# A second folded pair of steps in each round, added by accumulating transfers on the GpSimd queue

## The chip, the cores and the metric

The kernel runs on one core of one Trainium2 chip. The metric is the device time of one execution in microseconds. TensorE (PE) multiplies matrices into PSUM, ScalarE (ACT) and VectorE (DVE) work elementwise, GpSimd (POOL) and SyncE (SP) here mostly set things up and issue transfers; all of them run side by side and wait for one another on semaphores.

## What is computed

For each of 2048 samples of 40 feature vectors of 64 numbers, all 780 pairs of features are multiplied elementwise, each product goes through a layer of 64 units with relu and then a score, the scores of a sample go through a softmax, and the weighted sum of the products goes through a last linear map.

```python
# x: (2048, 40, 64); ROW, COL: the 780 pairs of features
p = x[:, ROW, :]
q = x[:, COL, :]
inner = p * q
h = jax.nn.relu(jnp.einsum('bpe,he->bph', inner, W1) + b1)
logits = jnp.einsum('bph,oh->bpo', h, W2) + b2
attn = jax.nn.softmax(logits, axis=1)
pooled = jnp.sum(inner * attn, axis=1)
y = pooled @ Wl.T + bl
```

## The kernel before

Two samples, one in the upper and one in the lower 64 partitions, make a duo, and two duos make a step: 512 steps, in 16 rounds of 32. Eight steps share a chunk of loaded inputs.

For each step, VectorE writes the products of all pairs into `inner` (line 664, line 657 for the last shift), four steps at a time and up to 16 steps ahead. TensorE runs the first layer on them (`first_layer`, line 446) in two halves, each a group of eight matmuls into one of three PSUM buffers called `slot`. ScalarE adds the bias, applies relu and writes the half into `hidden` (line 543), one of `RING` = 6 buffers, each 128 x 1560; that frees the slot. Once both halves are there, TensorE multiplies them by the scoring weights into `logit_bank` (`score`, line 473), again a group of eight matmuls. This score stands one step behind: behind the layer of step s comes the score of step s-1. Once per chunk a Gram matrix of the inputs is formed in between (line 409), copied by ScalarE (line 528) and stored by SyncE's transfers; at a round's end the Gram matrices of the round are loaded again for the weighted sums (`gram`, line 307).

A folded pair saves one score. For steps t and t+1 the layer's weights are scaled by the absolute values of the scoring weights (`w1_sized`, line 427), and the units are laid out so that one buffer has the units of one kind for both steps and the other those of the other kind. Then the two buffers, the first multiplied by a sign per partition, can be added, and one score with `sign_window` takes the place of two. `fold_hidden` (line 704) does this with one VectorE instruction at line 708, which multiplies by the sign and adds. There is one such pair in each round but the first, at step 16 of the round (`FOLD_AT`); VectorE's program has the fold ahead of its work for step t+8 (`FOLD_ADD_AT`), and TensorE's has the pair's score behind step t+5 (`FOLD_SCORE_AT`). `SCORE_GAPS` names a step of a round behind which no score is issued.

The order of work is written out by hand: every engine has one program, made at build time, and waits on semaphores in that order. A relu of step s waits for the score of step s-`RING`, since it writes the same buffer. VectorE stands still at three kinds of place: for its input chunk, for the logits of a round (line 693), and at the fold for ScalarE's relu of step t+1. GpSimd prepares constants at the start and has nothing to do behind that.

Of the kernel before, what the change touches and what calls it, by code (L numbers as in the profile page):

```python
# [6 lines left out]
ALU = mybir.AluOpType  # L7
# [12 lines left out]
def pair_attention_kernel(nc, x, w1, b1, w2, b2, wl, bl, y):  # L20
# [29 lines left out]
    SINGLE_STEPS = 4  # L50
    PAIR_STEPS = 32

    RING = 6
    INNER_RING = 16
    XT_RING = 3
    SCALED_RING = 2
# [6 lines left out]
    QUAD = 32  # L63
# [7 lines left out]
    with ExitStack() as ctx:  # L71
        def sb(name, shape, dt=F32):
            return ctx.enter_context(nc.sbuf_tensor(name, shape, dt))
# [4 lines left out]
        def sem(name):  # L78
            return ctx.enter_context(nc.semaphore(name))
# [14 lines left out]
        columns = sb("columns", [P, 4 * QUAD])  # L94
# [12 lines left out]
        gram = sb("gram", [P, STEP_DUOS * SPAN * FIELDS])  # L107
        hidden = [sb(f"hidden{s}", [P, STEP]) for s in range(RING)]
        logits = sb("logits", [P, PAIRS])
# [31 lines left out]
        vectors_ready = sem("vectors_ready")  # L141
        columns_ready = sem("columns_ready")
        windows_ready = sem("windows_ready")
        hidden_folded = sem("hidden_folded")
        b1_ready = sem("b1_ready")
        wl_ready = sem("wl_ready")
        w2_ready = sem("w2_ready")
# [7 lines left out]
        slots_emptied = sem("slots_emptied")  # L155
# [44 lines left out]
            return inner_counts[s, half]  # L200


        FOLD_AT = [16]
        FOLD_ROUND = 1
        FOLD_ADD_AT = 8
        FOLD_SCORE_AT = 5
        folded = [r * ROUND_STEPS + at for r in range(FOLD_ROUND, ROUNDS) for at in FOLD_AT]
        fold_of = {t + part: (t, part) for t in folded for part in range(2)}
        SCORE_GAPS = (13,)
        plain = [s for s in range(STEPS) if s not in fold_of]  # L210
        scores_between, scores_behind, scored = {}, {}, []
        for s in range(STEPS + 1):
# [3 lines left out]
            scores_behind[s] = []  # L216
            if s and not round_begins and not (s >= FOLD_ROUND * ROUND_STEPS and s % ROUND_STEPS in SCORE_GAPS):
                scores_behind[s] += [plain.pop(0)] if plain[0] < s else []
            if s - FOLD_SCORE_AT in folded:
                scores_behind[s].append(s - FOLD_SCORE_AT)  # L220
            scored += scores_between.get(s, []) + scores_behind[s]
        assert not plain and scored[-1] == STEPS - 1

        def scored_to(s):
            return scored.index(fold_of[s][0] if s in fold_of else s) + 1
# [23 lines left out]
        def count_to(*what):  # L249

            return place[what] + 1

        def banks_of(*what):
            return slot[place[what] % SLOTS]
# [85 lines left out]
        def _(pool):  # L340
# [43 lines left out]
            for quadrant in range(P // QUAD):  # L384
# [3 lines left out]
                nc.gpsimd.tensor_copy(sign_window[rows, at:at + 1], columns[rows, 3 * QUAD:3 * QUAD + 1]).then_inc(  # L388
                    windows_ready, 1)

        @block.tensor
        def _(pe):
            def wait_for_slot(*what):
# [57 lines left out]

            def score(s):
                if s in fold_of:
                    pe.wait_ge(hidden_folded, folded.index(s) + 1)
                    window = sign_window
                else:
                    pe.wait_ge(slots_emptied, count_to("layer", s, 1))
                    window = w2_window
                if s == 0:
                    pe.wait_ge(w2_ready, 1)  # L460
                if s == STEPS - 1:
                    pe.wait_ge(last_relu, 1)
                k = s % ROUND_STEPS
                if k == 0 and s:
                    pe.wait_ge(logits_kept, s // ROUND_STEPS)
                first = ROUND_STEPS - 1 - k
                for half in range(2):
                    for ab in range(2):
                        g = 2 * half + ab
                        at = half * PAIRS + ab * HALF  # L470
                        for j in range(STEP_DUOS):
                            rows = slice(j * TILE, (j + 1) * TILE)
                            last = nc.tensor.matmul(  # L473
                                logit_bank[g * QUAD:(g + 1) * QUAD, j * BANK:j * BANK + HALF],
                                window[rows, first:first + QUAD], hidden[s % RING][rows, at:at + HALF],
                                start=(k == 0), stop=(k == ROUND_STEPS - 1), tile_position=(j * TILE, g * QUAD))
                last.then_inc(steps_scored, 1)
# [45 lines left out]
        def _(act):  # L523
# [8 lines left out]
            def relu(s, half):  # L532
                if half == 0 and s >= RING:
                    act.wait_ge(steps_scored, scored_to(s - RING))
                if s == folded[0] and half == 0:
                    act.wait_ge(columns_ready, 1)
                bias = columns[:, (s - fold_of[s][0]) * QUAD:][:, 0:1] if s in fold_of else b1_col[:, 0:1]
                act.wait_ge(slots_filled, count_to("layer", s, half))
                if (s, half) == (STEPS - 1, 1):
                    nc.scalar.activation(hidden[s % RING][:, PAIRS:PAIRS + HALF], banks_of("layer", s, half)[:, 0:HALF],  # L540
                                         ACT.Relu, bias=b1_col[:, 0:1]).then_inc(slots_emptied, 1)
                    return
                nc.scalar.activation(  # L543
                    hidden[s % RING][:, half * PAIRS:(half + 1) * PAIRS].rearrange("p (a n) -> p a n", a=2),
                    banks_of("layer", s, half)[:, :].rearrange("p (a n) -> p a n", a=2)[:, :, 0:HALF],
                    ACT.Relu, bias=bias).then_inc(slots_emptied, 1)
# [78 lines left out]
        def _(dve):  # L625
# [75 lines left out]
                dve.wait_ge(vectors_ready, 1)  # L701
                nc.vector.transpose(columns[:, :], vectors[:, :]).then_inc(columns_ready, 1)

            def fold_hidden(t):
                if t == folded[0]:
                    dve.wait_ge(columns_ready, 1)
                dve.wait_ge(slots_emptied, count_to("layer", t + 1, 1))
                nc.vector.scalar_tensor_tensor(  # L708
                    out=hidden[t % RING][:, :], in0=hidden[t % RING][:, :], scalar=columns[:, 2 * QUAD:2 * QUAD + 1],
                    in1=hidden[(t + 1) % RING][:, :], op0=ALU.mult, op1=ALU.add).then_inc(hidden_folded, 1)  # L710

            def keep_max(r):
                nc.vector.tensor_scalar(stats[:, 0:STEP_DUOS, r], exp_bias[:, :], -1.0, b2_col[:, 0:1],
# [47 lines left out]
            for rows in (slice(0, HIDDEN), slice(HIDDEN, P)):  # L761
                nc.vector.transpose(w1_turned[rows, :], w1_rows[0:HIDDEN, :]).then_inc(w1_ready, 1)
            for s in range(STEPS):
                if s - FOLD_ADD_AT in folded:
                    fold_hidden(s - FOLD_ADD_AT)
                if s in group_at:
                    products(s, group_at[s])
                if s == 12:
                    turn_vectors()
                if s == 0:  # L770
                    turn(0, FIRST_BLOCKS, BLOCKS)
                if s in turn_after:
                    turn(turn_after[s], 0, BLOCKS)
                if s in spread_after:
                    extend(spread_after[s], 0, CHUNK_DUOS)
                    scale_rows(spread_after[s])
                r, after = s // ROUND_STEPS - 1, s % ROUND_STEPS
                if r >= 0:
                    if after == MAX_AT:
                        softmax_of_round(r)  # L780
                    for j in range(STEP_DUOS):
                        if after == SUMS_AT[j]:
                            sums_of_round(r, j)
# [51 lines left out]
```

## Time and profile before

| | us |
|---|---|
| median of 3 runs | 1079.37 (1079.04 to 1079.52) |
| the profiled execution | 1078.68 |
| its span, from the first to the last instruction | 1076.9 |
| TensorE matmuls busy | 1068.5 |
| VectorE busy | 1032.9 |
| ScalarE busy | 945.6 |
| GpSimd busy | 17.4 |

The busy shares are 99, 96, 88 and 2% of the span. The clock that TensorE was granted was 0.997 of full speed. The chain that ended last, followed back from the last instruction, lies on TensorE for 96% and on VectorE for 3%. The transfers are small beside that: SyncE's queue took 24.9% of the time of the 16 DMA engines.

### The profile page before, as it was taken

Reading aid. Unit: us, or ns where it says so; the run is one execution under the profiler, and the core shown is the slowest. Engines: PE = TensorE matmul, PEld = TensorE weight load, DVE = VectorE, ACT = ScalarE, POOL = GpSimd, SP = SyncE. Lnnn points to the kernel's source line nnn. Section 1 sums busy time; section 2 is a strip of 40 time slices with the busy share of each in tenths; the row PEclk is TensorE's granted clock in tenths of the full one; section 3 lists DMA queues with packets and bytes.
Section 4 is the critical chain, followed back from the end, with each engine's and each line's share of the span. In section 5 each row is a group of like instructions: output and inputs, shape, how many; then the busy total and the mean of one; then the engine's idle time right before and its main releaser. Section 6 shows DMA issues by size and latency. Waiting matters only on the chain.

```text
span 1076.9 us, 61911 instructions
## 1 busy us (share of the span) xinstructions
PE 1068.5 (99%) x28470; PEld 527.8 (49%) x28470; DVE 1032.9 (96%) x791; ACT 945.6 (88%) x1188; POOL 17.4 (2%) x25
## 2 busy tenths in 40 slices
PE   9999999999999999999999999999999999999997
PEld 4544444444444544445445544455444444554455
DVE  8999999999999999999999999999999999999993
ACT  6889898898988989889898998989889898898986
POOL 5100000000000000000000000000000000000000
PEclk9999999999999999999999999999999999999998
DMA  4231312313213222132222322223231322313201
GB/s 63 43 71 29 70 30 37 74 31 67 44 27 70 36 63 42 29 68 44 56 40 32 66 43 61 37 33 67 40 67 31 69 34 37 74 27 70 31 13 39
DMA packets 304448, 51.28 MB, mean 48 GB/s; under 512 B 300096, under 2 KB 300096, under 8 KB 304192
## 3 DMA queue, kind: packets, MB, share of 16 engines
q1 hardware_dynamic: 302688, 47.16, 24.9%
q8 instruction: 226, 3.70, 1.4%
q10 hardware_dynamic: 1504, 0.17, 0.1%
q14 instruction: 30, 0.25, 0.1%
HBM read 34.16 MB, written 13.12 MB: 44 GB/s over the span
## 4 chain that ended last, share of the span: by engine, by line
PE 96%; DVE 3%; ACT 0%; issue 0%; POOL 0%; POOLq 0%; ACTq 0%; DVEq 0%
PE slot L446 58%; PE logit_bank L473 29%; PE slot L409 4%; PE slot L427 4%; DVE inner L664 2%; PE logit_bank L482 0%; ACT hidden L543 0%; PE slot L510 0%; DVE xt L637 0%; DVE weighted L738 0%; DVE inner L657 0%; DVE x_scaled L653 0%; ACT weight L562 0%; DVE xt L645 0%; DVE exp_bias L728 0%
## 5 line engine op out<-in xcount | busy, mean ns | idle before, releaser
L543 ACT ACTIVATE hidden<-slot,b_col 128x780 f32<-128x780 f32 x963 | 821.1, 910 | 92.1 <-PE slot L446 91.7
L664 DVE TENSOR_TENSOR inner<-xt 128x3040 f32<-128x3040 f32 (+2 forms) x276 | 849.4, 3080 | 0.8 <-ACT xt L578 0.3
L446 PE MATMUL slot<-inner,w_turned 64*32 64x390 f32 x15424 | 737.9, 488 | 0.5 <-DVE inner L664 0.4
L446 PEld LDWEIGHTS slot<-inner,w_turned 64*32 64x32 f32 x15424 | 298.5, 107 | 310.7 <-issue 253.4
L473 PE MATMUL logit_bank<-hidden,w_window 64*32 64x390 f32 x7712 | 420.4, 487 | 0.2 <-ACT hidden L540 0.2
L473 PEld LDWEIGHTS logit_bank<-hidden,w_window 64*32 64x32 f32 x7712 | 152.0, 105 | 165.5 <-ACT hidden L543 69.3
L409 PEld LDWEIGHTS slot<-xt,x_scaled 64*40 64x40 f32 x4096 | 45.8, 117 | 41.7 <-issue 40.8
L528 ACT COPY gram_rows<-slot 128x640 f32<-128x640 f32 x64 | 44.3, 693 | 19.2 <-PE slot L409 18.9
L543 ACT ACTIVATE hidden<-slot,columns 128x780 f32<-128x780 f32 x60 | 51.4, 907 | 7.6 <-PE slot L427 7.6
L637 DVE STREAM_TRANSPOSE xt<-x_rows 128x640 f32<-128x640 f32 (+1 forms) x65 | 53.7, 827 | 2.5 <-DMA x_rows<-in_r_x 2.5
L409 PE MATMUL slot<-xt,x_scaled 64*40 64x40 f32 x4096 | 53.6, 205 | 0.7 <-issue 0.4
L427 PE MATMUL slot<-inner,w_sized 64*32 64x390 f32 x960 | 46.3, 487 | 0.0
L657 DVE TENSOR_TENSOR inner<-xt 128x160 f32<-128x160 f32 (+1 forms) x136 | 41.8, 307 | 0.0
L708 DVE SCALAR_TENSOR_TENSOR hidden<-hidden,columns 128x1560 f32<-128x1560 f32 x15 | 27.6, 1843 | 13.3 <-ACT hidden L543 13.3
L653 DVE TENSOR_SCALAR x_scaled<-xt,wl_col 128x640 f32<-128x640 f32 x63 | 34.4, 547 | 0.0
L427 PEld LDWEIGHTS slot<-inner,w_sized 64*32 64x32 f32 x960 | 21.4, 107 | 17.9 <-issue 4.4
L738 DVE SCALAR_TENSOR_TENSOR weighted<-weight,gram 128x380 f32<-128x380 f32 x32 | 28.0, 874 | 0.0
L693 DVE TENSOR_REDUCE exp_bias<-logits 128x2 f32<-128x780 f32 x15 | 14.5, 964 | 9.1 <-ACT logits L550 9.1
L645 DVE COPY xt<-xt 128x320 f32<-128x320 f32 (+1 forms) x64 | 20.5, 320 | 0.6
L562 ACT ACTIVATE weight<-logits,exp_bias 128x390 f32<-128x390 f32 x30 | 18.6, 620 | 0.0
L473 PE MATMUL logit_bank<-hidden,sign_window 64*32 64x390 f32 x240 | 13.0, 487 | 0.0
L720 DVE TENSOR_SCALAR hidden<-slot,b_col 128x390 f32<-128x390 f32 x1 | 0.6, 623 | 12.5 <-PE slot L446 12.5
(56 smaller groups left out, 80.9 us busy)
## 6 DMA issues: line engine op xcount, KB each, us to landing
x_rows<-in_r_x SPq DMA_DIRECT2D x252, 80.0 KB, 2.4
gram<-gram_dram SPq DMA_DIRECT2D x32, 400.0 KB, 3.7
gram_dram<-gram_rows SPq DMA_DIRECT2D x512, 12.5 KB
gram_dram<-gram_rows SPq DMA_DIRECT2D x256, 25.0 KB
x_rows<-in_r_x ACTq DMA_DIRECT2D x2, 60.0 KB, 2.2
x_rows<-in_r_x SPq DMA_DIRECT2D x2, 60.0 KB, 2.8
x_rows<-in_r_x SPq DMA_DIRECT2D x2, 20.0 KB, 1.7
x_rows<-in_r_x ACTq DMA_DIRECT2D x2, 20.0 KB, 2.1
```

The costliest lines, as they stand in the source:

```text
L409: last = nc.tensor.matmul(banks_of("gram", n)[j * TILE:j * TILE + FIELDS, at:at + FIELDS], x_scaled[n % SCALED_RING][rows, duo * FIELDS:(d ...
L427: last = nc.tensor.matmul(banks[to:to + QUAD, ab * BANK:ab * BANK + HALF], w1_sized[rows, part * QUAD:(part + 1) * QUAD], inner[rows, at:a ...
L446: last = nc.tensor.matmul(banks[to:to + QUAD, ab * BANK:ab * BANK + HALF], w1_turned[rows, part * QUAD:(part + 1) * QUAD], inner[rows, at: ...
L473: last = nc.tensor.matmul(logit_bank[g * QUAD:(g + 1) * QUAD, j * BANK:j * BANK + HALF], window[rows, first:first + QUAD], hidden[s % RING ...
L528: nc.scalar.copy(gram_rows[n % 2][:, :, :, :].rearrange("p a m n -> p a (m n)"), banks_of("gram", n)[:, :].rearrange("p (a n) -> p a n", a ...
L543: nc.scalar.activation(hidden[s % RING][:, half * PAIRS:(half + 1) * PAIRS].rearrange("p (a n) -> p a n", a=2), banks_of("layer", s, half) ...
L637: nc.vector.transpose(whole[:, duos, 0:FIELDS], x_rows[n % 2][:, first * BLOCK:last * BLOCK].rearrange("p (d f) -> p d f", f=FIELDS)).then ...
L653: nc.vector.tensor_scalar(x_scaled[n % SCALED_RING][:, :].rearrange("p (d f) -> p d f", f=FIELDS), whole[:, :, 0:FIELDS], wl_col[:, 0:1], ...
L657: nc.vector.tensor_tensor(window_view(inner, to + SHIFTS * SPAN, [[PAIRS, duos], [HALF, 2], [1, LAST]]), window_view(fields, at, [[EXT, du ...
L664: nc.vector.tensor_tensor(window_view(inner, to + half * HALF, [[PAIRS, duos], [SPAN, SHIFTS], [1, SPAN]]), window_view(fields, at + half ...
L708: nc.vector.scalar_tensor_tensor(out=hidden[t % RING][:, :], in0=hidden[t % RING][:, :], scalar=columns[:, 2 * QUAD:2 * QUAD + 1], in1=hid ...
L738: nc.vector.scalar_tensor_tensor(out=weighted[:, 0:main].rearrange("p (d i) -> p d i", i=SPAN), in0=weight[:, of:of + main].rearrange("p ( ...
```

## The change

Each round but the first now has two folded pairs, at its steps 12 and 20. The addition is no longer VectorE's: `sign_hidden` multiplies the buffer of step t by the sign in place, ahead of VectorE's work for step t+8, as soon as ScalarE's relu of step t is done. GpSimd then waits for that and for the relu of step t+1, and issues a transfer that reads the buffer of step t+1 and adds it into that of step t. The pair's score waits for the transfer and stands behind step t+7. `hidden` has eight buffers. No score is issued behind steps 12 and 20 of a round; since the score stream has then caught up, there is none behind 14 and 22 either.

```diff
-    RING = 6
+    RING = 8
...
-        hidden_folded = sem("hidden_folded")
+        hidden_signed = sem("hidden_signed")
+        pair_added = [sem(f"pair_added{s}") for s in range(2)]
...
-        FOLD_AT = [16]
+        FOLD_AT = [12, 20]
         FOLD_ROUND = 1
-        FOLD_ADD_AT = 8
-        FOLD_SCORE_AT = 5
+        FOLD_SIGN_AT = 8
+        FOLD_SCORE_AT = 7
...
-        SCORE_GAPS = (13,)
+        SCORE_GAPS = (12, 20)
...
+            for n, t in enumerate(folded):
+                pool.wait_ge(hidden_signed, n + 1)
+                pool.wait_ge(slots_emptied, count_to("layer", t + 1, 1))
+                pool.dma_start(hidden[t % RING][:, :], hidden[(t + 1) % RING][:, :], accum_op=ALU.add).then_inc(
+                    pair_added[n % 2], 16)
...
-                    pe.wait_ge(hidden_folded, folded.index(s) + 1)
+                    n = folded.index(s)
+                    pe.wait_ge(pair_added[n % 2], 16 * (n // 2 + 1))
                     window = sign_window
...
-            def fold_hidden(t):
+            def sign_hidden(t):
                 if t == folded[0]:
                     dve.wait_ge(columns_ready, 1)
-                dve.wait_ge(slots_emptied, count_to("layer", t + 1, 1))
-                nc.vector.scalar_tensor_tensor(
-                    out=hidden[t % RING][:, :], in0=hidden[t % RING][:, :], scalar=columns[:, 2 * QUAD:2 * QUAD + 1],
-                    in1=hidden[(t + 1) % RING][:, :], op0=ALU.mult, op1=ALU.add).then_inc(hidden_folded, 1)
+                dve.wait_ge(slots_emptied, count_to("layer", t, 1))
+                nc.vector.tensor_scalar(hidden[t % RING][:, :], hidden[t % RING][:, :],
+                                        columns[:, 2 * QUAD:2 * QUAD + 1], None, ALU.mult).then_inc(hidden_signed, 1)
...
-                if s - FOLD_ADD_AT in folded:
-                    fold_hidden(s - FOLD_ADD_AT)
+                if s - FOLD_SIGN_AT in folded:
+                    sign_hidden(s - FOLD_SIGN_AT)
```

On TensorE, steps 12 to 15 of the first round with folds read as follows before (L446 is the first layer, L473 the score, L409 the Gram matrix; the digit behind `slot` or `hidden` is the buffer):

```order
L446 MATMUL slot2<-inner,w1_turned 32x390 x8
L446 MATMUL slot0<-inner,w1_turned 32x390 x8
L473 MATMUL logit_bank<-hidden1,w2_window 32x390 x8
...
L446 MATMUL slot0<-inner,w1_turned 32x390 x8
L446 MATMUL slot1<-inner,w1_turned 32x390 x8
L409 MATMUL slot2<-xt0,x_scaled0 40x40 x32
L446 MATMUL slot0<-inner,w1_turned 32x390 x8
L446 MATMUL slot1<-inner,w1_turned 32x390 x8
L473 MATMUL logit_bank<-hidden2,w2_window 32x390 x8
L446 MATMUL slot2<-inner,w1_turned 32x390 x8
L446 MATMUL slot0<-inner,w1_turned 32x390 x8
L473 MATMUL logit_bank<-hidden3,w2_window 32x390 x8
```

And in the changed kernel, where line 434 is the folded layer, 453 the plain one, 481 the score and 416 the Gram matrix:

```order
L434 MATMUL slot1<-inner,w1_sized 32x390 x8
L434 MATMUL slot2<-inner,w1_sized 32x390 x8
L434 MATMUL slot0<-inner,w1_sized 32x390 x8
L434 MATMUL slot1<-inner,w1_sized 32x390 x8
L481 MATMUL logit_bank<-hidden3,w2_window 32x390 x8
L416 MATMUL slot2<-xt0,x_scaled0 40x40 x32
L453 MATMUL slot0<-inner,w1_turned 32x390 x8
L453 MATMUL slot1<-inner,w1_turned 32x390 x8
L453 MATMUL slot2<-inner,w1_turned 32x390 x8
L453 MATMUL slot0<-inner,w1_turned 32x390 x8
L481 MATMUL logit_bank<-hidden6,w2_window 32x390 x8
```

The score that stood between two layers moved behind the second one, so the layer's groups now stand in runs of four, first for steps 12 and 13, then for 14 and 15.

On VectorE, the fold of that round stood here before, ahead of the products for step 24 (L664 and L657 are products, L645 and L653 prepare the next chunk):

```order
L664 TENSOR_TENSOR inner<-xt0 128x8x380
L657 TENSOR_TENSOR inner<-xt0 128x16x10
L664 TENSOR_TENSOR inner<-xt0 128x8x380
L645 COPY xt1<-xt1 128x16x20
L653 TENSOR_SCALAR x_scaled1<-xt1,wl_col 128x640
L708 SCALAR_TENSOR_TENSOR hidden0<-hidden0,columns,hidden1 128x1560
L664 TENSOR_TENSOR inner<-xt1 128x8x380
```

In the changed kernel the same stretch, from the transpose ahead of step 20 to the products for step 28, is:

```order
L645 STREAM_TRANSPOSE xt1<-x_rows1 128x16x40
L716 TENSOR_SCALAR hidden4<-hidden4,columns 128x1560
L672 TENSOR_TENSOR inner<-xt0 128x8x380
L665 TENSOR_TENSOR inner<-xt0 128x16x10
L672 TENSOR_TENSOR inner<-xt0 128x8x380
L653 COPY xt1<-xt1 128x16x20
L661 TENSOR_SCALAR x_scaled1<-xt1,wl_col 128x640
...
L645 STREAM_TRANSPOSE xt2<-x_rows0 128x16x40
L716 TENSOR_SCALAR hidden4<-hidden4,columns 128x1560
L672 TENSOR_TENSOR inner<-xt1 128x8x380
```

The one instruction with two inputs became two with one input, the first four steps earlier and the second four steps later than the fold was.

## Rows read from the trace of the kernel before

**Rows 1.** The page's table of busy times: us, share of the span, instructions.

```profile
PE 1068.5 (99%) x28470; PEld 527.8 (49%) x28470; DVE 1032.9 (96%) x791; ACT 945.6 (88%) x1188; POOL 17.4 (2%) x25
```

**Rows 2.** Chain of waits, whole span, step 1 of two rounds: start, length, engine, line.

```profile
77.26 1.97 PE slot L446 x48
...
143.43 1.97 PE slot L446 x48
```

**Rows 3.** Chain of waits, the first round with a fold, pieces of steps 6 to 19.

```profile
87.85 1.47 PE slot L446 x32
...
99.81 1.31 PE slot L446 x32
101.12 0.66 PE logit_bank L473 x16
...
103.09 0.76 PE slot L409 x64
103.85 1.50 PE slot L446 x32
...
111.90 2.75 PE slot L446 x64
114.66 0.71 PE logit_bank L473 x16
```

**Rows 4.** Timeline, steps 18 and 19 of that round: start, length, engine, line.

```profile
111.67 2.99 PE L446 MATMUL slot<-inner,w_turned 64*32 64x390 f32 x64
112.71 0.91 ACT L543 ACTIVATE hidden<-slot,b_col 128x780 f32<-128x780 f32 x1 [0.25 <-PE slot L446]
112.71 3.31 ACT L543 ACTIVATE hidden<-slot,b_col 128x780 f32<-128x780 f32 x4 [0.25 <-PE slot L446]
113.77 0.89 PE L446 MATMUL slot<-inner,w_turned 64*32 64x390 f32 x16
114.47 0.89 PE L473 MATMUL logit_bank<-hidden,w_window 64*32 64x390 f32 x16
```

**Rows 5.** Timeline of VectorE, from step 20 of that round to the next fold.

```profile
107.81 3.28 DVE L664 TENSOR_TENSOR inner<-xt 128x3040 f32<-128x3040 f32 x1
...
115.18 1.84 DVE L708 SCALAR_TENSOR_TENSOR hidden<-hidden,columns 128x1560 f32<-128x1560 f32 x1
116.93 3.32 DVE L664 TENSOR_TENSOR inner<-xt 128x3040 f32<-128x3040 f32 x1
...
179.46 1.84 DVE L708 SCALAR_TENSOR_TENSOR hidden<-hidden,columns 128x1560 f32<-128x1560 f32 x1
```

**Rows 6.** Groups by line, shapes apart: count, busy us, mean ns, idle before, releaser.

```profile
L653 DVE TENSOR_SCALAR x_scaled<-xt,wl_col 128x640 f32<-128x640 f32 x63 | 34.4, 547 | 0.0
L708 DVE SCALAR_TENSOR_TENSOR hidden<-hidden,columns 128x1560 f32<-128x1560 f32 x15 | 27.6, 1843 | 13.3 <-ACT hidden L543 13.3
...
L713 DVE TENSOR_SCALAR stats<-exp_bias,b_col 128x2 f32<-128x2 f32 x16 | 3.7, 229 | 0.6
```

**Rows 7.** Timeline, step 12's layer in two rounds, and VectorE at step 20.

```profile
99.60 1.52 PE L446 MATMUL slot<-inner,w_turned 64*32 64x390 f32 x32
...
364.29 1.52 PE L446 MATMUL slot<-inner,w_turned 64*32 64x390 f32 x32
...
368.74 3.28 DVE L664 TENSOR_TENSOR inner<-xt 128x3040 f32<-128x3040 f32 x1
```

**Rows 8.** Transfers (KB, us to landing); stretches: busy times, clock, DMA share, GB/s.

```profile
x_rows<-in_r_x SPq DMA_DIRECT2D x252, 80.0 KB, 2.4
gram<-gram_dram SPq DMA_DIRECT2D x32, 400.0 KB, 3.7
...
out_y<-y_out SPq DMA_DIRECT2D x1, 8.0 KB, 1.4
...
327.00:330.00 3.00, 3.00 (x80) 1.39 (x72) 3.00 (x3) 2.54 (x4) 0.00 (x0) 1.00 0.99 297
369.90:380.10 10.20, 10.20 (x256) 5.06 (x248) 9.22 (x7) 9.18 (x12) 0.00 (x0) 1.00 0.36 55
```

## The prediction

> **What bounds the kernel now.** I read the page's table of busy times first, then the chain of waits for one round, then the timeline of the engines around the places that the change touches. TensorE is busy for 1068.5 of 1076.9 us [rows 1], and the chain repeats one pattern per round of 32 steps: 66.17 us from one round's first piece to the next [rows 2]. Inside a round nearly every piece of the chain is TensorE's. A step is 1.31 us of first layer (two groups of eight matmuls, 0.655 each) and 0.66 of scoring (one group); a Gram step adds 0.76 and lengthens the layer behind it to 1.47 or 1.50 [rows 3]. So time is won only by taking groups off TensorE, and only as far as nothing else holds it.
>
> One place shows what else can hold it. Where a step has no score behind it, four layer groups stand in a row: the piece is 2.75 us, not 4 x 0.655 = 2.62, and the score behind it 0.71, not 0.66 [rows 3]. The timeline says why [rows 4]. The first of the four starts at 111.67; ScalarE's relu of it runs from 112.71 for 0.91 us to 113.62; the fourth group, which needs that PSUM slot, starts at 113.77 instead of 111.67 + 3 x 0.655 = 113.64. The relus then follow at 0.80 us, and the score at 114.47 starts just behind the second one (112.71 + 0.80 + 0.91). Three slots turn over in about 2.11 us, and TensorE alone would need 1.97.
>
> VectorE is the second limit. From the fold in the first folding round to that in the next, neither of which waited, it took 179.46 - 115.18 = 64.28 us [rows 5], against TensorE's 66.17: it gains 1.9 us a round until the fold has to wait for ScalarE (13.3 us over the 15 folds [rows 6]).
>
> **The change, part by part.** (1) *Fifteen more folded pairs.* Each takes away one score group: 15 x 0.655 = 9.8 us off TensorE.
>
> (2) *New gaps.* There is now no score behind steps 12, 14, 20 and 22 of a round (before: 13, 18, and 13 was followed by a Gram matrix, which hides it). That makes two runs of four per pair: steps 12-13, and, behind a score and a Gram matrix, 14-15. By the slot cycle read above each costs 2.11 - 1.97 = 0.145, and the second also 0.04 for its score, which needs the relu of step 14. The score behind the first run belongs to step 11 and is ready. Per pair 0.33, for 30 pairs 9.9 us. Removed with the old order are one run of four a round (0.13 + 0.05) and 0.03 at step 13 (1.50 against 1.47): 15 x 0.21 = 3.1 us. So TensorE gains 9.8 - 9.9 + 3.1 = **3.1 us**, a fifth of a microsecond a round and not 0.66. Bounds: with one run of four per pair (4.4 us in place of 9.9) the gain is 8.6; with a second run that loses 0.35 us (it lies directly behind the 0.16 that a Gram matrix costs) it is a loss of 3.2. I take the slot cycle, since it is read off the same engines.
>
> (3) *VectorE.* The fold of 1.84 us [rows 6] goes; its place in VectorE's order is 1.75 us (115.18 to 116.93 [rows 5]). Two sign multiplications come. The trace has that instruction at 2 elements (229 ns) and at 640 (547 ns) [rows 6], 0.50 ns an element, so 1560 elements take about 1.0 us; the upper bound is the fold's own 1.84. VectorE's round becomes 64.28 - 1.75 + 2.0 = 64.5 us, still under TensorE's 66.0, and its cost is nothing. At the upper bound it is 66.2, and VectorE sets the pace by 0.2 us a round.
>
> (4) *The adding transfer* carries 128 x 1560 x 4 bytes = 0.80 MB, and TensorE's scoring of the pair waits for it. GpSimd's queue holds nothing but these 30 transfers after its start, so only the next transfer stands behind a waiting one. How much time is there? From the end of step t's layer to the wanted score lie step t+1 with its run (1.31 + 0.145), a score (0.66), the Gram matrix and step t+2 (0.76 + 1.50), step t+3 and its score (1.31 + 0.145 + 0.70), three plain steps (5.91) and step t+7 with its score (1.97): 14.4 us. VectorE gets to the sign later than ScalarE's relu allows. In a settled round the layer of step 12 ends at 364.29 + 1.31 = 365.60, so the score is wanted at 380.0; VectorE is free at 368.74 [rows 7], the sign ends at 369.74, step 13's relus are over by 364.29 + 1.97 + 0.655 + 2.11 = 369.0, and **10.2 us** are left. In the first folding round the layer ends at 99.60 + 1.31 = 100.91 and the score is wanted at 115.3, but VectorE comes free only at 107.81 [rows 5, 7] and the sign ends at 108.81: **6.5 us** are left. In between VectorE makes up 66.0 - 64.5 = 1.5 us a round, so the budgets are about 6.5, 8.0, 9.5, 10.2 and so on. The pair at step 20 has about half a microsecond more each time.
>
> How long is the transfer? No row shows one that adds, or one issued by GpSimd. The nearest: the two loads of `gram`, 0.82 MB together, kept the DMA engines full for 3 us at 297 GB/s, and the shortest landing in the table is 1.4 us for 8 KB [rows 8]. If the 0.80 MB were only read once: 2.7 + 1.4 = 4.1 us, the lower bound. Adding needs both sides read, 5.4 + 1.4 = 6.8 us. If both reads and the write came one after the other (8.1), with 2.4 us to land and the 0.36 of the engines' time that other transfers take in the settled window (3.7 us [rows 8]), it is 14.2, the upper bound. If the 0.36 slow it throughout, 6.8 becomes 5.4 / 0.64 + 1.4 = 9.8. I take **8.3 us**, the middle of 6.8 and 9.8. That fits all budgets but the first: TensorE waits 8.3 - 6.5 = 1.8 us there, and what the second falls short is then made up. As the wait lets VectorE catch up, it is paid once and not per round.
>
> (5) *Eight buffers instead of six* let relus run until the score of step t is late by eight steps; they cost SBUF and no time.
>
> Sum: -9.8 + 9.9 - 3.1 + 1.8 = -1.2 us. Against the profiled execution's 1078.68 that is 1077.5. The median of the runs, 1079.37, lies 0.7 above that execution, so I forecast **1078.2 us**, 0.11% less. A measurement of this kernel can tell about 0.2% (2.2 us) from no change.
>
> **The rivals.** *The transfer fits everywhere*, being over in 6.5 us or less, because the reads of both sides overlap and the Gram stores take only what is left: no wait, -3.1 us, 1076.3. For it: it needs less than the 6.8 us of two full reads by only 0.3, and the loads of `gram` reach 297 GB/s while ending in HBM's rows. Against: other transfers take 0.36 of the engines in that stretch [rows 8]. The Trainium skill has a rule that says so too (DMA: Bandwidth & Descriptors, "Anatomy of one DMA"): about 2.0 us and the bytes at 436 GB/s for a transfer that GpSimd issues, an estimate of 3.8 us here, and 5.7 us if both sides are read one after the other. By it this rival would hold; no row here shows such a transfer.
>
> *The transfer outlasts its budget in every round*, the case in which the kernel gets slower. From 9.6 us on, the one wait (9.6 - 6.5) eats the 3.1; from 10.2 on, TensorE waits at step 19 of each of the 15 rounds. At 11 us: 4.5 once, 14 x 0.8, less 3.1: 12.6 us, 1092. At 12 us: 5.5 + 14 x 1.8 - 3.1 = 27.6, 1107. For it: the upper bound of 14.2, and queue, add and write-back that no row shows. Against: it takes more than both reads at the rate of a loaded machine.
>
> *The sign costs as much as the fold did*, 1.84 us: the budgets shrink by 0.84 and VectorE sets the pace: -3.1 + 1.8 + 0.8 + 15 x 0.2 = +2.5 us, about 1081.9. Against: both instructions of that kind in the trace.
>
> *ScalarE costs less than the slot cycle says* (the bound of part 2): -8.6 + 1.8 = -6.8, 1072.6.
>
> **How the numbers follow.** The forecast's own case (transfer of 6.5 to 10.2 us) has 0.42; its own times run from 1076.3 to 1080.0. The transfer that fits everywhere has 0.24, ScalarE's lower cost 0.05, the late transfer 0.26, the dear sign 0.03. Faster by over 0.2% (below 1077.2) are the second and third and a fifth of the first: 0.38. Slower (above 1081.5) is the late transfer and half of the dear sign: 0.27. Within it: 0.35. The range runs from 1074.5, a little under the case that fits everywhere, to 1100, a transfer of about 11.5 us; it leaves out the cheap ScalarE and a later transfer.
>
> **What would show it.** Right: `hidden_signed` multiplications of about 1.0 us; pieces of four layer groups of about 2.75 us at four places per round; a round of about 66.0 us in the chain; the issue-to-landing time of the adding transfer at 7 to 9 us, with a wait of TensorE's scoring for it in the first folding round only. Wrong: a landing time over 10 us, with TensorE waiting in front of the sign-window score behind steps 19 and 27 of every round; or a round of 65.5 us, if the gaps cost ScalarE nothing.

## The result and the profile after

The changed kernel takes 1138.46 us in the median (1132.79 to 1148.92), the kernel before in the same comparison 1079.2 (1078.14 to 1079.52): 1.0562 times as long, 95% interval 1.0474 to 1.065. The profiled execution took 1132.79 us, span 1131.0, against 1078.68 and 1076.9: the span is 54.1 us longer.

From the page of the kernel after: busy times (answering to [rows 1]), transfers by queue (packets, MB, share of 16 engines), the sign multiplication, and the adding transfer (KB, us to landing). PEld is TensorE's loading of weights, which runs beside its matmuls.

```profile
PE 1088.7 (96%) x28230; PEld 557.1 (49%) x28230; DVE 1035.5 (92%) x806; ACT 944.7 (84%) x1188; POOL 44.4 (4%) x55
...
q0 software_dynamic: 4320, 23.96, 11.1%
q8 instruction: 225, 3.69, 1.4%
...
L716 DVE TENSOR_SCALAR hidden<-hidden,columns 128x1560 f32<-128x1560 f32 x30 | 30.3, 1010 | 6.9 <-ACT hidden L551 6.9
...
hidden<-hidden POOLq DMA_DIRECT2D x30, 780.0 KB, 6.7
```

TensorE runs 240 matmuls fewer and yet is busy 20 us longer; its share falls to 96%, and no other engine's is higher. The sign costs 1.0 us and the transfer lands in 6.7 us, both as hoped for. So neither of the new operations is slow; the loss is elsewhere. The waits tell where (us in total, times, longest), first of the kernel before, then of after:

```profile
ACT gram L572 <- DMA gram<-gram_dram: 1.0, 2, 0.7
...
PE slot L409 <- issue: 0.4, 1, 0.4
```

```profile
PE slot L453 <- issue: 26.4, 25, 2.6
...
ACT gram L580 <- DMA gram<-gram_dram: 10.5, 7, 3.0
...
PEld logit_bank L481 <- DMA hidden<-hidden: 0.2, 1, 0.2
```

TensorE waits for the transfer once, for 0.2 us. But it stands still 25 times in front of the plain layer for nothing that the profile names ("issue"), and ScalarE waits for the load of `gram` 7 times, 10.5 us in all against 1.0. The chain of waits shows the first kind as pieces of "issue" in the middle of a group (start, length):

```profile
658.41 2.77 PE slot L434 x64
...
662.59 2.93 PE slot L453 x64
665.52 0.71 PE logit_bank L481 x16
...
670.17 0.93 PE slot L453 x17
671.10 0.90 issue
...
685.93 0.63 PE slot L453 x10
686.57 2.64 issue
```

The first three rows answer to the run of four in [rows 3]: 2.77, and 2.93 with 0.71 behind a Gram matrix, as predicted. The issue pieces are new. One falls into a step's layer after 17 of its 32 matmuls, the other after 10: inside a group, where the program has no wait. The rounds of the same chain, to be held against 66.17 in [rows 2]:

```profile
78.01 1.97 PE slot L453 x48
...
144.98 1.97 PE slot L453 x48
...
213.81 1.97 PE slot L453 x48
...
1057.12 1.97 PE slot L453 x48
```

The first round with folds takes 66.97 us, the second 68.83, and the 13 from 144.98 to 1057.12 take 70.16 on the mean: some 4 us lost per round, in nearly every round.

What happens at 686.57? The transfers of after by queue, first from 678.5 to 686.3, then from 686.5 to 687.5:

```profile
q0 software_dynamic: 132, 0.80, 54.0%
q1 hardware_dynamic: 241, 0.04, 3.5%
...
q1 hardware_dynamic: 641, 0.05, 48.1%
q8 instruction: 1, 0.02, 6.1%
```

q0 is the adding transfer. In the 4 us from 682.2 to 686.2 it takes 105.1% of all 16 engines (up to 19 of its packets are under way at once, so their times add up to more than 16 engines' worth); all other queues are nearly shut out. Queue q1, with the Gram stores, moves 241 packets in the first 7.8 us, and 641 in the single microsecond behind the transfer. q8, the queue of instructions, has none at all in the first stretch, and one as soon as the transfer is through. That packet starts at 686.8, and TensorE, idle for 2.64 us, goes on 2.4 us after it (timeline):

```profile
689.20 1.18 PE L453 MATMUL slot<-inner,w_turned 64*32 64x390 f32 x19 [2.64 <-issue]
```

From 60 us on, q8's packets start 4.7 us apart in the median; 3.69 MB in 225 packets is 16.4 KB each, and TensorE's 56,460 instructions (matmuls and weight loads) would be 251 to a packet. That q8 feeds TensorE is inferred from these counts and from what follows; a second queue of this kind, q14, has only 31 packets. A transfer keeps nearly all engines busy for 4.0 us. In 27 of the 30 transfers no q8 packet starts in that time, and in the other three one starts in its last microsecond. The next packet comes within 1.3 us of the end, and in 18 cases that is 7 to 9.4 us after the one before. 17 of these 18 are followed by a standstill of more than 0.4 us, and three of the other twelve.

All 24 such standstills behind the first 20 us end 2.2 to 2.7 us after a q8 packet starts, 20 of them after the first packet behind a transfer. The other four (0.6 to 1.0 us) follow the regular packet just ahead of the next transfer; why is open. The experiments below leave the same mark: in those with transfers, all 103 standstills without a releaser of more than 0.3 us, again behind the first 20 us, end 2.2 to 2.9 us after a q8 packet starts.

The engines' own instructions are hardly slower: on the mean, ScalarE's relu takes 911 ns after and 910 before, VectorE's products 3087 and 3080, a matmul of the plain layer 490 and 488. So the transfers do not harm by slowing the engines' access to SBUF.

The second kind of loss, the chain in the first round that has it (SPq is SyncE issuing a transfer, DMA a transfer on its way):

```profile
194.08 1.26 SPq L296
...
198.43 1.90 DMA gram_dram<-gram_rows
...
200.77 5.43 DMA gram<-gram_dram
...
206.48 0.92 ACT hidden L551
...
207.53 1.69 PE slot L453 x32
```

The transfer at 192.0 to 196.0 falls on the twelve Gram stores, so SyncE needs 1.26 us to issue one of them (0.36 in the median); the load of `gram` lands 5.43 us after it starts, against 3.7 in [rows 8]; ScalarE waits for it with the relus queued behind, and TensorE waits for ScalarE.

### The profile page after: what moved, and what is told of

Its sections match the earlier page's. It is cut to its first block, busy times and chain, and to the rows that moved or that the text cites. A ratio compares the mean times of both kernels' runs of the same rounds, so it can differ in the third digit from the quotient of the medians.

```text
span 1131.0 us, 61504 instructions
## 1 busy us (share of the span) xinstructions
PE 1088.7 (96%) x28230; PEld 557.1 (49%) x28230; DVE 1035.5 (92%) x806; ACT 944.7 (84%) x1188; POOL 44.4 (4%) x55
## 3 DMA queue, kind: packets, MB, share of 16 engines
q0 software_dynamic: 4320, 23.96, 11.1%
q8 instruction: 225, 3.69, 1.4%
## 4 chain that ended last, share of the span: by engine, by line
PE 91%; issue 3%; SPq 2%; DMA 2%; ACT 1%; DVE 1%; ACTq 0%; DVEq 0%
PE slot L453 52%; PE logit_bank L481 27%; PE slot L434 7%; PE slot L416 4%; SPq L296 2%; DMA gram<-gram_dram 1%; ACT hidden L551 0%; DMA gram_dram<-gram_rows 0%; DVE inner L672 0%; DMA x_rows<-in_r_x 0%; ACT gram_rows L536 0%; PE slot L518 0%; DVE weighted L745 0%; SPq L308 0%; DVE xt L645 0%
## 5 line engine op out<-in xcount | busy, mean ns | idle before, releaser
L551 ACT ACTIVATE hidden<-slot,b_col 128x780 f32<-128x780 f32 x903 | 770.5, 911 | 138.8 <-PE slot L453 138.2
L672 DVE TENSOR_TENSOR inner<-xt 128x3040 f32<-128x3040 f32 (+2 forms) x276 | 851.2, 3087 | 0.8 <-issue 0.2
L453 PEld LDWEIGHTS slot<-inner,w_turned 64*32 64x32 f32 x14464 | 305.1, 107 | 326.2 <-issue 256.8
L481 PE MATMUL logit_bank<-hidden,w_window 64*32 64x390 f32 x7232 | 429.4, 488 | 2.1 <-issue 1.2
L551 ACT ACTIVATE hidden<-slot,columns 128x780 f32<-128x780 f32 x120 | 99.5, 912 | 17.2 <-PE slot L434 17.2
L434 PE MATMUL slot<-inner,w_sized 64*32 64x390 f32 x1920 | 95.3, 490 | 0.0
L395 POOL DMA_DIRECT2D hidden<-hidden x30 | 26.0, 867 | 1039.9 <-DVE hidden L716 725.9
L434 PEld LDWEIGHTS slot<-inner,w_sized 64*32 64x32 f32 x1920 | 42.0, 106 | 43.7 <-issue 32.8
L645 DVE STREAM_TRANSPOSE xt<-x_rows 128x640 f32<-128x640 f32 (+1 forms) x65 | 53.9, 829 | 2.7 <-DMA x_rows<-in_r_x 2.7
L716 DVE TENSOR_SCALAR hidden<-hidden,columns 128x1560 f32<-128x1560 f32 x30 | 30.3, 1010 | 6.9 <-ACT hidden L551 6.9
L481 PE MATMUL logit_bank<-hidden,sign_window 64*32 64x390 f32 x480 | 36.2, 487 | 0.1
L653 DVE COPY xt<-xt 128x320 f32<-128x320 f32 (+1 forms) x64 | 20.7, 323 | 0.5
```

Of the source, the lines that this page charges most:

```text
L434: last = nc.tensor.matmul(banks[to:to + QUAD, ab * BANK:ab * BANK + HALF], w1_sized[rows, part * QUAD:(part + 1) * QUAD], inner[rows, at:a ...
L453: last = nc.tensor.matmul(banks[to:to + QUAD, ab * BANK:ab * BANK + HALF], w1_turned[rows, part * QUAD:(part + 1) * QUAD], inner[rows, at: ...
L481: last = nc.tensor.matmul(logit_bank[g * QUAD:(g + 1) * QUAD, j * BANK:j * BANK + HALF], window[rows, first:first + QUAD], hidden[s % RING ...
L551: nc.scalar.activation(hidden[s % RING][:, half * PAIRS:(half + 1) * PAIRS].rearrange("p (a n) -> p a n", a=2), banks_of("layer", s, half) ...
L645: nc.vector.transpose(whole[:, duos, 0:FIELDS], x_rows[n % 2][:, first * BLOCK:last * BLOCK].rearrange("p (d f) -> p d f", f=FIELDS)).then ...
L672: nc.vector.tensor_tensor(window_view(inner, to + half * HALF, [[PAIRS, duos], [SPAN, SHIFTS], [1, SPAN]]), window_view(fields, at + half ...
```

## The experiments

Two theories: the transfers harm others by **holding the DMA engines** (theory 1), or the **new order** does, with its gaps and buffers (theory 2). In the second batch theory 1 was split: does the length of one uninterrupted hold count (A), the bytes (B), or adding as such (C)? Each time below is a median, with the ratio to the kernel before in the same comparison (its medians: 1078.45, 1079.02 and 1078.68 us in the three batches). Diffs are against the changed kernel unless said.

**The new order without the transfers.** VectorE adds and multiplies in one instruction, as before; everything else is as in the changed kernel.

```diff
-            for n, t in enumerate(folded):
-                pool.wait_ge(hidden_signed, n + 1)
-                pool.wait_ge(slots_emptied, count_to("layer", t + 1, 1))
-                pool.dma_start(hidden[t % RING][:, :], hidden[(t + 1) % RING][:, :], accum_op=ALU.add).then_inc(
-                    pair_added[n % 2], 16)
...
-                    pe.wait_ge(pair_added[n % 2], 16 * (n // 2 + 1))
+                    pe.wait_ge(hidden_signed, n + 1)
...
-                nc.vector.tensor_scalar(hidden[t % RING][:, :], hidden[t % RING][:, :],
-                                        columns[:, 2 * QUAD:2 * QUAD + 1], None, ALU.mult).then_inc(hidden_signed, 1)
+                nc.vector.scalar_tensor_tensor(
+                    out=hidden[t % RING][:, :], in0=hidden[t % RING][:, :], scalar=columns[:, 2 * QUAD:2 * QUAD + 1],
+                    in1=hidden[(t + 1) % RING][:, :], op0=ALU.mult, op1=ALU.add).then_inc(hidden_signed, 1)
```

> The changed kernel with VectorE's old instruction (multiply by the sign and add, 1.84 us) in place of the sign and the transfer; two pairs a round, order, gaps and eight buffers stay. If the transfers are what costs (theory 1: they hold the DMA engines, so that TensorE's instruction fetches and the Gram matrices come late), it takes 1074 to 1082 us. If the longer order, the gaps or the buffers cost it (theory 2), it stays above 1110 us.

Measured: 1076.78 us, 0.9985 (0.9975 to 0.9994), span 1074.5. From its page and its waits:

```profile
PE 1066.1 (99%) x28230; PEld 522.7 (49%) x28230; DVE 1057.0 (98%) x806; ACT 943.4 (88%) x1188; POOL 17.9 (2%) x25
```

```profile
ACT gram L575 <- DMA gram<-gram_dram: 0.9, 1, 0.9
...
PE slot L411 <- issue: 0.5, 1, 0.5
```

Both losses are gone, with the same order, gaps and eight buffers. Theory 2 falls. This is also the fastest version of the study, 0.15% under the kernel before. The same 28,230 matmuls are busy for 1066.1 us here and 1088.7 in the changed kernel, so part of the loss lies inside rows that count as busy (56.5 us of span = 22.6 more busy + 33.9 more idle). Both kernels give TensorE the same matmuls in the same order, so these can be held against each other one by one: by an estimate from their start times, some 38 of the 56.5 us are lost within 3 us of the standstills without a releaser, 6 at TensorE's waits for ScalarE, and 12 elsewhere, which is left open.

**The transfers without the new order.** The kernel before, with 30 adding transfers between two idle tiles at nearly the places where the changed kernel has its own (in the fourth round with folds the first starts to move 31.1 us into the round, against 29.5 there); nobody uses the result.

```diff
+            idle_at = [r * ROUND_STEPS + at for r in range(FOLD_ROUND, ROUNDS) for at in (14, 22)]
+            for n, s in enumerate(idle_at):
+                pool.wait_ge(slots_emptied, count_to("layer", s, 1))
...
+                pool.dma_start(idle_to[:, :], idle_from[:, :], accum_op=ALU.add).then_inc(idle_added[n % 2], 16)
```

> The kernel before with 30 adding transfers of the same size from GpSimd between two tiles that nothing else uses, issued behind steps 14 and 22 of each round but the first; nobody waits for them. Theory 1: slower by 30 to 60 us, TensorE idle with no releaser named for over 15 us, and the Gram loads late. Theory 2 (a wait for the transfer or the order): no change, 1078 to 1081 us.

Measured: 1110.04 us, 1.0273 (1.0244 to 1.0301). Its waits:

```profile
ACT gram L588 <- DMA gram<-gram_dram: 21.3, 12, 3.4
...
PE slot L462 <- ACT hidden L559: 10.0, 7, 2.4
...
PE slot L425 <- issue: 4.2, 7, 1.1
```

A transfer that nobody waits for costs 31.6 us. Theory 1 stands, but the mix differs: here the late `gram` weighs most, and the standstills total 7.3 us (three groups), not the 15 or more that were expected. One of them, 1.1 us, lies at 15 us, ahead of all transfers, as most kernels here have one (0.4 us in the kernel before).

**The late Gram load taken out of the way.** ScalarE mends `gram` at step 2 of the next round, not at step 28.

```diff
-                if (s - MEND_AT) % ROUND_STEPS == 0:
-                    mend_gram((s - MEND_AT) // ROUND_STEPS - 1)
+                if s == STEPS + MEND_AT:
+                    mend_gram(ROUNDS - 1)
+                elif s > ROUND_STEPS and s % ROUND_STEPS == 2:
+                    mend_gram(s // ROUND_STEPS - 1)
```

> The changed kernel with ScalarE's repair of the loaded Gram rows (which waits for the Gram load) moved from step 28 of a round to step 2 of the next one; nobody needs it before VectorE's sums. If the late Gram load holds ScalarE and by it TensorE in most of the rounds, 15 to 40 us are won. If TensorE's own standstills without a releaser (29 us) carry the loss, at most 12 us are won.

Measured: 1126.33 us, 1.0453 (1.0402 to 1.0504). Its waits:

```profile
PE slot L453 <- issue: 29.6, 26, 3.2
...
ACT gram L580 <- DMA gram<-gram_dram: 0.7, 1, 0.7
```

The wait for `gram` goes from 10.5 to 0.7 us and the time falls by some 12; the intervals of the two ratios just overlap, so that size is rough. The standstills stay, as the smaller of the two expectations had it.

**The pairs moved away from the Gram stores**, to steps 8 and 16 of a round.

```diff
-        FOLD_AT = [12, 20]
+        FOLD_AT = [8, 16]
...
-        SCORE_GAPS = (12, 20)
+        SCORE_GAPS = (8, 16)
```

> The changed kernel with its pairs at steps 8 and 16 of a round, and the gaps with them, so that the transfers run between the Gram stores (steps 13 to 18, 21 to 26) and not beside them. If what costs is that both want the DMA engines at once, it falls to 1076 to 1095 us. If a transfer alone starves TensorE's instruction fetch, TensorE still stands still for 20 to 30 us without a releaser, and the time stays over 1100 us.

Measured: 1103.47 us, 1.0224 (1.0208 to 1.0241). Its waits:

```profile
PE slot L416 <- issue: 11.2, 8, 1.9
...
PE slot L453 <- issue: 5.3, 6, 1.6
```

More than half of the loss goes, but neither expectation came whole: the time stays over 1100 us, with fewer standstills than the 20 to 30 us that went with it. ScalarE's wait for `gram` is out of its list, and the chain names no store. What is left (25 us) has standstills of 11.2 + 5.3 us in front of Gram matrices and layers. Place matters, yet no place tried is free. No run has this order with VectorE adding, so what the order itself costs at steps 8 and 16 is not shown.

**The transfer in two halves**, the second issued when the first has landed.

```diff
-                pool.dma_start(hidden[t % RING][:, :], hidden[(t + 1) % RING][:, :], accum_op=ALU.add).then_inc(
-                    pair_added[n % 2], 16)
+                pool.dma_start(hidden[t % RING][:, 0:PAIRS], hidden[(t + 1) % RING][:, 0:PAIRS],
+                               accum_op=ALU.add).then_inc(half_added[n % 2], 16)
+                pool.wait_ge(half_added[n % 2], 16 * (n // 2 + 1))
+                pool.dma_start(hidden[t % RING][:, PAIRS:2 * PAIRS], hidden[(t + 1) % RING][:, PAIRS:2 * PAIRS],
+                               accum_op=ALU.add).then_inc(pair_added[n % 2], 16)
```

> The changed kernel with each adding transfer issued as two of 780 columns, the second only when the first has landed (about 3.5 to 4.5 us each instead of one of 6.7). The same 30 x 0.80 MB move. Theory A (what delays TensorE's instruction fetch is the length of one uninterrupted hold of the DMA engines): the fetch gets through between the halves, the unexplained standstills in front of the layers fall from some 26 us to under 12, the time to 1095-1115 us. Theory B (the bytes count, however they are cut): the standstills stay at 22 to 32 us and the time at 1128 to 1148.

Measured: 1110.09 us, 1.0287 (1.025 to 1.0325). Its waits:

```profile
ACT gram L584 <- DMA gram<-gram_dram: 12.9, 7, 2.7
...
PE slot L457 <- issue: 4.9, 9, 1.0
...
PE logit_bank L485 <- DMA hidden<-hidden: 4.7, 2, 2.9
...
PE slot L420 <- issue: 1.6, 2, 1.3
```

Same bytes, and the standstills fall from some 28 us to 6.5: A. But only the standstills do. The late `gram` stays at 12.9 us, and two landings of 4.5 us no longer fit the first budgets, so TensorE now waits 4.7 us for the sum; 31.1 us of loss are left.

**Half the rows** (0 to 63); the upper 64 rows of a pair are left without their sum.

```diff
-                pool.dma_start(hidden[t % RING][:, :], hidden[(t + 1) % RING][:, :], accum_op=ALU.add).then_inc(
+                pool.dma_start(hidden[t % RING][0:TILE, :], hidden[(t + 1) % RING][0:TILE, :], accum_op=ALU.add).then_inc(
```

> The changed kernel with the adding transfer over rows 0 to 63 of the 128 only: half the bytes, and the upper 64 rows of a pair are left without their sum. Theory A (length of the hold): a transfer of half the length, 3.5 to 4.5 us, so most standstills go: 1085 to 1100 us. Theory B (bytes): half of the loss of 59 us stays, about 1108. If the landing stays near 6.7 us with half of the engines used, the fetch would be late wherever its engine is among those, and the loss would be half as well.

Measured: 1132.72 us, 1.0488 (1.046 to 1.0515). From its page, and a wait:

```profile
q0 software_dynamic: 2400, 11.98, 10.9%
...
hidden<-hidden POOLq DMA_DIRECT2D x30, 390.0 KB, 6.3
```

```profile
PE slot L453 <- issue: 28.8, 28, 2.1
```

None of the three numbers came, because the premise was wrong: half the bytes hold the engines as long as all of them (10.9% against 11.1%) and land in 6.3 us. So the loss of 53.7 us, almost the full one, with standstills of 28.8 us in 28 places, speaks against B and for A.

**Plain copies** between the idle tiles, and **two copies back to back**. The first diff is against the run with adding transfers between idle tiles, the second against the run with one copy (it also counts the semaphore by 32 in place of 16).

```diff
-                pool.dma_start(idle_to[:, :], idle_from[:, :], accum_op=ALU.add).then_inc(idle_added[n % 2], 16)
+                pool.dma_start(idle_to[:, :], idle_from[:, :]).then_inc(idle_added[n % 2], 16)
```

> The kernel before, with 30 transfers of 0.80 MB from one idle SBUF tile to another, as in the run with adding transfers between idle tiles (1110.04 us), but plain copies. If adding is what holds the DMA engines (read of both sides, add, write), the copy lands in 4 to 5 us and the time is 1080 to 1095; if any 0.80 MB of long packets does it, the landing is about 6 us and the time 1105 to 1115.

```diff
                 pool.dma_start(idle_to[:, :], idle_from[:, :]).then_inc(idle_added[n % 2], 16)
+                pool.dma_start(idle_two[:, :], idle_from[:, :]).then_inc(idle_added[n % 2], 16)
```

> The kernel before with, at each of the 30 places, two plain copies of 0.80 MB issued back to back between idle tiles (one copy gave 1081.42 us and landed in 4.5 us; an adding transfer there gave 1110.04 and landed in 6.5). Theory A (the length of the hold): the two together keep the DMA engines full for about 4 us as one adding transfer does, so standstills and late Gram loads come back: 1100 to 1115 us. Theory C (adding is special, by what it does to the queue or to the SBUF tiles): 1081 to 1088 us, at twice the bytes.

Measured: 1081.42 us, 1.0024 (1.0014 to 1.0033), for one copy, and 1108.45, 1.0274 (1.0248 to 1.0299), for two. Page of the run with one, then of the run with two:

```profile
q0 software_dynamic: 4320, 23.96, 5.7%
...
idle_to<-idle_from POOLq DMA_DIRECT2D x30, 780.0 KB, 4.5
```

```profile
q0 software_dynamic: 8640, 47.93, 11.2%
...
idle_to<-idle_from POOLq DMA_DIRECT2D x30, 780.0 KB, 4.8
idle_two<-idle_from POOLq DMA_DIRECT2D x30, 780.0 KB, 6.9
```

Waits of the run with two:

```profile
ACT gram L589 <- DMA gram<-gram_dram: 27.5, 15, 3.3
...
PE slot L463 <- issue: 3.3, 5, 0.9
```

Two copies in a row cost what one adding transfer did there (1110.04), with the same share, though in another mix: more waiting for `gram` (27.5 us against 21.3) and fewer standstills. It is not the adding as such; C falls.

**Adding in four pieces**, each issued when the one before has landed, between the idle tiles (diff against the run with adding transfers there).

```diff
-                pool.dma_start(idle_to[:, :], idle_from[:, :], accum_op=ALU.add).then_inc(idle_added[n % 2], 16)
+                for q in range(4):
...
+                    part = slice(q * STEP // 4, (q + 1) * STEP // 4)
+                    pool.dma_start(idle_to[:, part], idle_from[:, part], accum_op=ALU.add).then_inc(
+                        idle_added[at % 2], 16)
```

> The kernel before with adding transfers between idle tiles as in the run that gave 1110.04 us, but each cut into four of 390 columns, one issued when the one before it has landed. Same bytes, same adds, holds of about 1 us in place of 4. Theory A (length of the hold): 1079 to 1085 us, no unexplained standstill of TensorE. Theory C (adding as such): 1100 to 1112 us.

Measured: 1084.4 us, 1.0072 (1.0044 to 1.01).

```profile
q0 software_dynamic: 17280, 23.97, 14.2%
...
idle_to<-idle_from POOLq DMA_DIRECT2D x120, 195.0 KB, 3.6
```

```profile
ACT gram L592 <- DMA gram<-gram_dram: 3.3, 4, 1.3
...
PE slot L429 <- issue: 3.1, 3, 1.6
```

The same adds of the same bytes cost 5.7 us in place of 31.6, although the engines spend more time on them in total (14.2% against 11.1%). ScalarE's wait for `gram` falls from 21.3 us to 3.3. The standstills are not gone, as A had it: 3.4 us are left of 7.3, and 1.1 us of both lie at the start, ahead of all transfers.

**Both cures at once**: two halves, at steps 8 and 16 (the two diffs above together).

> Two serial halves, and the pairs at steps 8 and 16 of a round instead of 12 and 20, where the one-piece transfer gave 1103.47 us. Theory A: the remaining 25 us fall to under 12, 1080 to 1090 us. Theory B: 1100 to 1106.

Measured: 1096.15 us, 1.0164 (1.0139 to 1.0189), above the 1080 to 1090 that A had and below the 1100 of B. TensorE stands still for 6.8 us in front of Gram matrices and waits 6.5 us, in 7 places, for the second half's landing: pieces shorten the hold and lengthen the way to the sum.

The length of one hold is the queue's share times the span, through the number of holds (for the changed kernel 0.111 x 1131.0 / 30):

```
run                        us per hold   landing   time against before
adding, changed kernel     4.2           6.7       +59.3 us
  64 rows only             4.1           6.3       +53.7
  two halves               2.3 (x 2)     4.5       +31.1
adding, idle tiles         4.1           6.5       +31.6
  two copies back to back  4.1           4.8, 6.9  +29.8
  four pieces              1.3 (x 4)     3.6       +5.7
  one copy                 2.1           4.5       +2.4
adding, steps 8 and 16     4.0           6.6       +25.0
  two halves               2.2 (x 2)     4.4       +17.1
```

## Why the prediction was wrong

**The step that failed is part 4, the adding transfer.** It priced only TensorE's wait for the sum: "TensorE waits 8.3 - 6.5 = 1.8 us there". What the transfer does to the other users of the DMA engines had no term. Against the new order with VectorE adding, it cost 1138.46 - 1076.78 = 61.7 us, about 2 us for each of the 30 transfers. The text had the two halves of it in its hands: it took 0.36 of the engines for other transfers in that stretch and asked only how these slow the adding one, not the other way round; and it read off the `gram` loads, which keep the engines full for 3 us [rows 8], how long its transfer would be, and not what such a stretch does to whoever else needs the engines. The queue of TensorE's instructions, a line of the page, was not counted among the users at all.

The sentence that GpSimd's queue holds nothing but these transfers was true, but contention was not in that queue. It was in the 16 engines behind all queues.

Point by point. **Part 1 and 2** (order, -3.1 us): the run with this order and VectorE adding gives a span 2.4 us shorter, its median 1.7; the runs of four came out at 2.77, 2.93 and 0.71. Right in kind, a little high, though not a clean test, since VectorE folds twice a round in that run and is busy for 98%. **Part 3** (sign, about 1.0 us): 1010 ns. Right. **Part 4, the landing**: 8.3 us taken, 6.4 to 8.0 and 6.7 in the median measured. So the 6.8 us of two full reads was the closer end, and the one wait of 1.8 us came out at 0.2. By the rate at which the page read in the prediction has transfers run (DMA: Bandwidth & Descriptors in the Trainium skill, "Anatomy of one DMA") 3.8 us were estimated, or 5.7 with both sides read in turn; the plain copy took 4.5 and the adding transfer 6.7. **Part 5** (buffers at no cost): nothing speaks against it, since the run with VectorE adding has the eight buffers and is 1.7 us faster; no run changed the buffers alone.

**The rivals.** The transfer did fit everywhere but for that 0.2 us, as the first rival had it, and the time was still not 1076.3. The late transfer, the only way to "slower" that had a chance of weight, did not happen: the kernel got slower by a mechanism that no rival named. That is why 1138 lies beyond every time that it worked out, the longest of which was 1107. The sign that was named for "wrong", a landing of over 10 us or TensorE waiting at the sign-window score, stayed away too; the profile's own line for it was "issue", which the prediction did not speak of.

What is shown and what is argued: that the transfers cause the loss and the order does not (the first two experiments), that TensorE's standstills go with the length of an uninterrupted hold and with neither bytes nor adding (halves, 64 rows, quarters), that between idle tiles the whole loss does (copies, quarters), and that the late `gram` is one part of it (the late mend). In the changed kernel the hold alone does not set the whole loss: two halves of 2.3 us still cost 31.1 us. That TensorE's standstills come from late instruction packets rests on their times in the traces: 24 of 24 there and 103 of 103 in the other runs with transfers. No run changed the fetching itself, and a late packet need not cost time: three come 7 us or more after the one before in the kernel before, which has no standstill behind its first 20 us. How much a hold costs depends on its place in the round (59 us in the changed order, 32 in the old one); the study did not settle what sets that.

The Trainium skill says how such packets come about (Runtime: NRT & Kernel Launch, "Instruction fetch mechanics"): an engine's instructions are refilled in blocks of 16 KiB, which its sequencer fetches through a DMA queue of its own while it runs the block before, at a cost that is mostly hidden. The 16.4 KB per packet agree, and hidden the cost was in the two runs without such transfers, which have no standstill behind their first 20 us.

## What to carry to other kernels

A transfer that nobody waits for is not free: ask who else needs the DMA engines while it runs, and count the queue of instructions among them, above all where an engine with tens of thousands of small instructions sets the time. Keep one uninterrupted hold short (between idle tiles 30 of 2.1 us cost 2.4 us in all, 30 of 4.1 us some 30), in pieces that are issued one after another if the wait for the last piece allows it (in the changed kernel halves still cost 31.1 us, TensorE's wait for the second among them), and away from transfers whose end is waited for. "Issue" idle in the middle of a group is the sign to look for, together with a gap in the instruction queue.

## What the hardware showed that was not expected

An adding transfer holds the engines twice as long as a copy of the same bytes: 4.1 against 2.1 us for 0.80 MB. Half the rows of the same width take as long as all: 11.98 MB in 2400 packets had a share of 10.9%, 23.96 MB in 4320 one of 11.1%, so a packet took 0.82 us on the mean (0.109 x 16 x 1132.1 / 2400) in place of 0.46. The Trainium skill has a reason that fits (SBUF — State Buffer, "Door 1: The DMA port swizzle"): the speed follows from how many of SBUF's 16 DMA ports the rows reach, and rows 0 to 63 reach half of them; by that, the rows would have to be spread and not halved to gain, which no run here tried.
